# A four-layer graph network: GpSimd's products start later, and the last layer's rows are made inside layer three's edge loop

### What is the reference?

```python
x = _layernorm(x + layer0(x, ...))   # edges: gather, weight by a small MLP, mean over targets
x = _layernorm(x + layer1(x, ...))   # edge messages, summed by source, then a bilinear update per node
x = _layernorm(x + layer2(x, ...))   # as layer0, with cos(angle) * self + sin(angle) * conv
x = _layernorm(x + layer3(x, ...))   # as layer0, MLP with relu

# layer 2
f_s, f_v = lin1(node_input) * a ; gs, gv = f_s[edge_src], f_v[edge_src]   # the rows that are gathered
mid = segment_sum(edge_feat(gs, gv, edge_attr, mlp(edge_scalars)), edge_dst) / 4
angle = 0.1 * (mid_s @ lin3_w) / sqrt(96) * a
out2 = cos(angle) * self_connection + sin(angle) * conv(mid)
# layer 1, per node: products of two feature vectors, contracted with a weight
u0 = einsum('nu,nv,uvw->nw', xs, a0, Wu_ss) + einsum('nui,nvi,uvw->nw', xv, a1, Wu_vv) + ...
```

### What was edited?

In `bilinear`, POOL's vector products of block b wait until DVE has issued the comparisons of block b+1 (`read`) instead of DVE's own products of block b; one of DVE's two product groups goes to ACT. In layer 2's edge loop, the first 20 of 25 blocks get, at lags of 2 to 6 blocks, their angle, gated sum, normalisation, transposition, rows, self term and row store; ACT copies the rows out of PSUM. `publish(3)` and the stages before it handle the last five blocks alone. In layer 3's loop the last normalisation and the store of the output are done per block as well, all but the last three or four. Functions for the same in layer 0 exist, but `HEADS` leaves them out. More blocks are unrolled at the loops' start and end, and some semaphores are merged.

```diff
+EARLY = NB - U
+HEADS = (2,)
...
-                        pool.wait_ge(z["z_s"], b * 2 + 2)
+                        pool.wait_ge(z["read"], b + 2)
                         held()
                         for i in range(3):
...
                 read(0)
+                dve.sem_inc(z["read"], 1)
                 with dve.Fori(1, NB) as b:
                     outer(b - 1)
                     read(b)
+                    dve.sem_inc(z["read"], 1)
                     update(b - 1)
...
                     dve.wait_ge(z["ax"], b + 2)
-                    for p in range(2):
+                    for p in range(1):
...
                         act.wait_ge(z["zT_ps"], b * NG + 8)
                         act.sem_inc(go, 1)
-                        for p in (2, 3):
+                        for p in (1, 2, 3):
...
+    # ACT, layer 2's loop
+                        if l != 3 and early(l, b, 4 if l == 0 else 5):
+                            turned(b - (4 if l == 0 else 5))
                         if since(b, 1):
                             transposed(b - 1)
+                        if l == 2 and early(l, b, 3):
+                            sine(b - 3)
+                        if since(b, 3) if l == 3 else early(l, b, 3 if l == 0 else 4):
+                            root(b - (4 if l == 2 else 3))
+                        if since(b, 3) and (l == 3 or l in HEADS):
+                            nc.scalar.activation(small[:, 15, 4:5], blk_id[:, 0:1], FC[l]["act"])
...
+                    def rows(c):
+                        act.wait_ge(lsem["out_ps"], c + (vb + 1))
...
+                            a = av[:, ds(c, 1)]
+                            nc.scalar.activation(row_out[:, 0, 0:D], banks[7][:, 0:D], ACT.Copy, scale=a)
+                            nc.scalar.activation(self_all[:, ds(c, 1), :], banks[7][:, D:2 * D].unsqueeze(1), ACT.Copy,
+                                                 scale=a).then_inc(lsem["row"], 1)
...
+    # PE, layer 2's loop
+                        if since(b, 1) and l in HEADS:
+                            pe.wait_ge(nsem["conv"], past + b)
...
+                        if l != 3 and early(l, b, lag):
+                            turned(b - lag)
...
+                        if l != 3 and early(l, b, lag):
+                            rows(b - lag)
...
+    # DVE, layer 2's and layer 3's loops
+                        if l == 2 and early(l, b, 6):
+                            joined(b - 6)
+                        if since(b, 3) if l == 3 else early(l, b, 3 if l == 0 else 4):
+                            normalised(b - (4 if l == 2 else 3))
+                        if l == 2:
+                            if early(l, b, 3):
+                                gated(b - 3)
+                                variance(b - 3)
+                            if early(l, b, 2):
+                                angle(b - 2)
+                        elif since(b, 2):
+                            update(b - 2, l == 3 or early(l, b, 2))
...
+                    def gated(c):
...
+                        dve.wait_ge(lsem["ang_out"], c + 1)
+                        v.tensor_tensor(col(1), col(8), a, ALU.mult)
+                        step(v.tensor_tensor(col(3), col(9), col(9), ALU.mult))
+                        step(v.tensor_scalar(col(3), col(3), -2.0, 1.0, ALU.mult, ALU.add))
+                        step(v.tensor_tensor(col(0), col(3), a, ALU.mult))
+                        step(v.scalar_tensor_tensor(x, self_all[:, ds(c, 1), :], col(0), x, ALU.mult, ALU.add))
+                        step(v.scalar_tensor_tensor(x, conv_all[:, ds(c, 1), 0:D], col(1), x, ALU.mult, ALU.add))
+                        v.bn_stats(stats[:, ds(c, 1), :], x).then_inc(stats_sem, 1)
...
+    # between layer 2 and layer 3: the last five blocks alone
-                    v.tensor_tensor(self_all[:, :, :], self_all[:, :, :],
-                                    sm(0).unsqueeze(2).broadcast_to([P, NB, D]), ALU.mult)
+                    v.tensor_tensor(self_all[:, lo:NB, :], self_all[:, lo:NB, :],
+                                    sm(0).unsqueeze(2).broadcast_to([P, NB - lo, D]), ALU.mult)
...
+        def round_count(l):
+            return 1 if l - 1 in HEADS else NB // U
...
-            sp.wait_ge(final, NB)
-            sp.dma_start(out.rearrange("(b p) d -> p b d", p=P), x_all[:, :, :]).then_inc(out_done, 16)
-            sp.wait_ge(out_done, 16)
+            for c in range(NB - 4, NB):
+                store(c)
+            sp.wait_ge(out_done, 16 * NB)
```

More of the change, by code:

```diff
@@ L347, in rounds @@
             body(0, True)
-            with eng.Fori(1, n) as u:
-                body(u, False)
+            if not isinstance(n, int) or n > 1:
+                with eng.Fori(1, n) as u:
+                    body(u, False)
         credits = []
@@ L385, in gnn_kernel, with blocks, since, early @@
         chunks = {l: (128, 128, 128, 65 if l == 0 else 64) for l in FC}
[L387 to L391, removed]
+        def blocks(eng, body):
+            for b in range(U + 1):
+                body(b)
+            with eng.Fori(U + 1, NB - 3) as b:
+                body(b)
+            for b in range(NB - 3, NB):
+                body(b)
+        def since(b, k):
+            return not isinstance(b, int) or b >= k
+        def early(l, b, lag):
+            return l in HEADS and (not isinstance(b, int) or 0 <= b - lag < EARLY)
+        def round_count(l):
+            return 1 if l - 1 in HEADS else NB // U
+        def bodies(l):
+            done = sum(round_count(k) for k in range(l))
+            return round_count(l), U * done, done
+        def headed(l):
+            return EARLY * sum(h < l for h in HEADS)
         @block.sync
@@ L411, in publish, with body @@
             def publish(l):
-                with sp.Fori(0, NB // U) as u:
+                n, pb, sb_ = bodies(l)
+                def body(u, first):
                     for k in range(U):
-                        sp.wait_ge(psem["row"], NB * l + u * U + k + 1 + U)
+                        g = u * U + k + (0 if n > 1 else EARLY)
+                        sp.wait_ge(psem["row"], pb + u * U + k + 1 + U)
                         sp.sem_inc(go, 1)
@@ L418, in publish @@
                             sp.sem_inc(go, 1)
-                        sp.dma_start(table[l][ds((u * U + k) * P, P), :], row1[:, k, :] if l == 1 else row_out[:, k, :])\
+                        sp.dma_start(table[l][ds(g * P, P), :], row1[:, k, :] if l == 1 else row_out[:, k, :])\
                             .then_inc(psem["stored"][k], 16)
+                rounds(sp, n, body)
                 for k in range(U):
-                    sp.wait_ge(psem["stored"][k], 16 * (NB // U) * (l + 1))
+                    sp.wait_ge(psem["stored"][k], 16 * (sb_ + n))
+                if n == 1:
+                    sp.wait_ge(lsem["stored"], 16 * headed(l))
             publish(0)
@@ L467, in _, with store, block_edges @@
                     np_ = passes(sp)
-                    with sp.Fori(0, NB) as b:
+                    lag = 5 if l == 0 else 6
+                    def store(c):
+                        if l == 3:
+                            sp.wait_ge(final, c + 1)
+                            sp.sem_inc(go, 1)
+                            sp.dma_start(out[ds(c * P, P), :],
+                                         x_all[:, ds(c, 1), :].rearrange("p o d -> p (o d)")).then_inc(out_done, 16)
+                            return
+                        sp.wait_ge(lsem["row"], c + (headed(l) + 1))
+                        sp.sem_inc(go, 1)
+                        sp.dma_start(table[l + 1][ds(c * P, P), :], row_next if l == 0 else row_out[:, 0, :])\
+                            .then_inc(lsem["stored"], 16)
+                    def block_edges(b):
                         n = table_reg(sp, 0, b, MAXB)
@@ L478, in _ @@
                                     attributes(g0 + i, group, a)
+                        if l == 3:
+                            if since(b, 4):
+                                store(b - 4)
+                        elif early(l, b, lag):
+                            store(b - lag)
+                    blocks(sp, block_edges)
                     total = (table_reg(sp, 1, NB - 1, MAXB) + table_reg(sp, 0, NB - 1, MAXB)) * np_
@@ L684, in body @@
                         if l in (1, 2):
-                            nc.scalar.activation(x_all[:, ds(u * U + k, 1), :], xs[:, k:k + 1, :], ACT.Copy)\
+                            nc.scalar.activation(x_all[:, ds(g, 1), :], xs[:, k:k + 1, :], ACT.Copy)\
                                 .then_inc(q["back"], 1)
-                rounds(act, NB // U, body)
+                rounds(act, n, body)
             publish(0)
@@ L754, in convolved, with own, turned @@
                             .then_inc(nsem["conv"], 1)
-                    def block_edges(b, first):
+                    def own(c, turned):
+                        act.wait_ge(lsem["own_ps"], c + 1)
+                        if turned:
```

(164 more changed lines are left out.)

160 lines of the change are left out of this document (102 added, 58 removed).

### What does the profiler show before the change?

One profiled execution on the slowest core, in us unless ns is written; L12 is line 12 of the kernel. 1 busy time (PEld: TensorE's weight loads), 2 busy tenths in 40 slices (PEclk: granted clock), 3 DMA queues, 4 the chain that ended last, 5 costly groups with the idle time before them and its releaser, 6 DMA issues.

```text
span 5558.1 us, 112358 instructions
## 1 busy us (share of the span) xinstructions
PE 4209.9 (76%) x22938; PEld 2579.6 (46%) x22939; DVE 2985.4 (54%) x7492; ACT 1854.9 (33%) x6066; POOL 3423.9 (62%) x3399
## 2 busy tenths in 40 slices
PE   3788887887666666577777777788877688888887
PEld 2344444444555444455556553333333344544444
DVE  5566666553434333288888874444444544444444
ACT  1333333332222222133343442333333224443343
POOL 0777777735777777532323324777777547777776
PEclk9888899988777888799999987988998879999999
DMA  2323323322222222233323212222222222222222
GB/s 73 72 71 71 71 71 71 71 78 86 79 80 79 79 79 80 83 91 85 86 80 92 77 49 55 69 69 69 69 69 69 50 53 70 70 70 70 70 70 72
DMA packets 317015, 405.67 MB, mean 73 GB/s; under 512 B 124600, under 2 KB 227752, under 8 KB 316856
## 3 DMA queue, kind: packets, MB, share of 16 engines
q0 software_dynamic: 156288, 267.35, 18.6%
q1 hardware_dynamic: 155158, 135.00, 9.4%
q10 hardware_dynamic: 5538, 3.00, 0.2%
HBM read 319.26 MB, written 85.77 MB: 73 GB/s over the span
## 4 chain that ended last, share of the span: by engine, by line
issue 17%; POOL 17%; DVE 9%; PE 7%; DMA 5%; DVEq 1%; SPq 1%; POOLq 1%; ACT 0%; ACTq 0%
POOL gathered L582 17%; PE ps L1081 3%; DMA idx_slot<-in_src_t 3%; DVE upd L1372 3%; DVE attr L1342 2%; DVE agg_in L1362 2%; DMA gathered<-msgs 2%; PE ps L909 1%; PE ps L910 1%; PE ps L963 0%; SPq L435 0%; DVEq L338 0%; PE ps L931 0%; PE ps L890 0%; PE ps L1112 0%
## 5 line engine op out<-in xcount | busy, mean ns | idle before, releaser
L582 POOL DMA_INDIRECT gathered<-table,idx_slot x2448 | 2340.7, 956 | 1063.5 <-issue 1052.2
L772 ACT ACTIVATE ebuf<-ps,mask_k 128x96 f32<-128x96 f32 (+1 forms) x3030 | 752.7, 340 | 1060.2 <-PE ps L956 1043.7
L564 POOL DMA_INDIRECT msgs<-gathered,idx_slot x808 | 789.4, 977 | 363.5 <-issue 174.2
L963 PE MATMUL ps<-ebuf 128*128 128x448 f32 (+1 forms) x1512 | 804.9, 616 | 201.8 <-DVE ebuf L1494 88.3
L1518 DVE TENSOR_TENSOR ebuf<-ps,gathered 128x256 f32<-128x256 f32 x606 | 257.2, 424 | 1155.7 <-POOLq L580 1072.3
L945 PE MATMUL ps<-w,hidT 64*128 64x192 f32 (+1 forms) x4872 | 725.4, 362 | 4.7 <-ACT hidT L698 4.7
L945 PEld LDWEIGHTS ps<-w,hidT 64*128 64x128 f32 (+1 forms) x4872 | 539.1, 197 | 344.9 <-issue 268.9
L956 PE MATMUL ps<-ebuf 128*32 128x320 f32 x4848 | 460.0, 452 | 260.6 <-DVE ebuf L1528 260.6
L1523 DVE TENSOR_TENSOR ebuf<-ps,gathered 128x384 f32<-128x384 f32 x1212 | 613.3, 548 | 0.0
L613 POOL TENSOR_TENSOR aggT<-x_all,conv_all 128x1024 f32 x75 | 162.7, 2196 | 672.8 <-DVE ebuf L1353 656.8
L937 PE MATMUL ps<-attr,w 128*128 128x256 f32 (+1 forms) x1224 | 524.0, 511 | 40.0 <-DMA attr<-in_a8T 17.7
(11 more groups left out here) (301 smaller groups left out, 5048.0 us busy)
## 6 DMA issues: line engine op xcount, KB each, us to landing
gathered<-msgs SPq DMA_DIRECT2D x244, 322.0 KB, 2.9
gathered<-table,idx_slot POOLq DMA_INDIRECT x2448
ebuf<-table SPq DMA_DIRECT2D x202, 75.0 KB
msgs<-gathered,idx_slot POOLq DMA_INDIRECT x808, 2.4
table<-ebuf SPq DMA_DIRECT2D x25, 400.0 KB, 2.3
attr<-in_a16T SPq DMA_DIRECT2D x408, 16.0 KB
attr<-in_a8T SPq DMA_DIRECT2D x408, 8.0 KB
table<-row_out SPq DMA_DIRECT2D x75, 80.0 KB, 1.6
```

The lines of the kernel that those rows point to most:

```text
L564: pool.indirect_dma_start(msgs[:, :], bass.IndirectOffsetOnAxis(ap=idx_slot[:, s0:s0 + 1], axis=0), gathered[:, h, j, :], None).then_inc(q ...
L582: pool.indirect_dma_start(gathered[:, h, j, 0:D], None, table[l][:, :], bass.IndirectOffsetOnAxis(ap=idx_slot[:, h * BT + j:h * BT + j + 1 ...
L772: last = nc.scalar.activation(stage[:, a, c1:c1 + V * m].rearrange("p (m c) -> p m c", c=V), win_chunks[:, c0:c0 + step * (m - 1) + 1:step ...
L963: mm(ps_node[:, 0:wagg], s2[:, a, :], stage[:, a, 0:wagg], start=False, stop=False)\
```

### How fast was the old version?

| what | value |
|---|---|
| median of 3 runs | 5543.3 us (5534.24 to 5545.47) |
| the profiled execution, and its span | 5559.9 us, 5558.1 us |
| busy: PE, DVE, ACT, POOL | 76%, 54%, 33%, 62% |
| gathers of layers 0, 2, 3 (L582, POOL) | 2448, 956 ns each |
| one-hot comparisons of `bilinear` (L1342, DVE) | 244, mean 1469 ns |
| vector products of `bilinear` (L613, POOL) | 75, mean 2196 ns |
| chain that ended last: issue, POOL, DVE, PE, DMA | 17%, 17%, 9%, 7%, 5% |

### What happened to the run time?

The edit saved 3.0% of the run time.

The kernel took 5376.8 us (median of 4 runs, 5370.05 to 5382.45) against 5544.4 us before (median of 4 runs beside it): a ratio of 0.970, 95% interval 0.968 to 0.972. The profiled execution of after took 5376.0 us with a span of 5372.8 us, 185.3 us less than the span before. Which stretch holds these us isn't known.

The account below looks back on a forecast made before the run. DVE was taken to set the end of the bilinear stage, and POOL's gathers the layers' pace. Bilinear, gap, end and block work gave 5543 - 90 - 65 - 10 + 25 = 5403 us, range 5320 to 5490.

Parts of the forecast that it names:

- The slowing of the comparisons: Bilinear stage: DVE's comparisons take 2.2 us each beside POOL's products against 0.69 alone, losing about 190 us of DVE.
- That the update would hardly be slowed: Bilinear stage: DVE's update, its products reading one operand from PSUM, is hardly slowed by POOL's five operations beside it.
- the sign: Whole kernel: slower, about 5640 us, if POOL slows the update and block work stalls the gathers; chance 0.09.
- About half of the freed time comes back: Bilinear stage: of about 190 us lost, 90 us gained, as freed comparisons wait for message DMA and TensorE.
- POOL's late result: Bilinear stage: POOL's result may come 2 us late for TensorE's last contractions of a block.
- POOL's five operations of a block: Bilinear stage: moved beside DVE's update, they take about 12 us, by the 6.55 us for three.
- The product group moved to ACT: Bilinear stage: one product group goes to ACT, counted within the stage's 90 us gain.
- The gap between layers 2 and 3: Between the gathers of layers 2 and 3: 65 us saved, 14 whole-tensor operations, 6 statistics, 45 publish rounds.
- The price of the block work: Gather loops: hiding the moved work costs 25 us, read from layer 0's pace of 1.273 us against 1.254.
- The end of layer 3: After layer 3's gathers, the end of the kernel: 10 us gained.

### Why was the prediction right, and where its terms were off?

**The cause of the gain is the wait that moves POOL's vector products from beside DVE's comparisons to beside DVE's update.** With that wait alone put back, the kernel took 5495.4 us, ratio 0.990 against 0.970 for the whole change: about 112 of the change's 168 us. The comparisons' mean was 1469 ns before, 691 after and 1307 with the wait put back. The wait is worth nearly as much without the product group that moved to ACT: with that group left on DVE, it shortened layer 1's bilinear stage from 967.3 to 869.5 us.

*The slowing of the comparisons* was read rightly from three comparisons in 6.64 us beside three POOL products in 6.55: 190 us were put on it, and 352.9 - 166.7 = 186 us left DVE. The Trainium skill says, on its page "SBUF — State Buffer" in the section "Who interferes with whom", that a DVE instruction with two SBUF inputs contends with a GpSimd instruction that reads SBUF, while one with at most one SBUF input outside the two-port modes, or a tensor_reduce, does not. The traces agree: the comparisons (two inputs in SBUF) took 2.2 us beside POOL, and the update's products from PSUM (1222 ns) and its sums (2286 ns) did not change beside it.

*That the update would hardly be slowed* was an assumption in the prediction, and it decided the sign; the means stayed within 1 ns.

*About half of the freed time comes back*, as waits for message DMA and TensorE and by a late result of POOL: right in kind. Waits for messages rose by 96 us (68.1 to 163.8), waits for TensorE before the comparisons fell by 14. The stage gained 108.8 us where 90 were counted. POOL's late result was put at 2 us a block; DVE's wait for TensorE's last contraction rose by 13 us in 25 blocks (4.9 to 17.8, of which 9.7 in the last block). POOL itself ran faster away from the comparisons (a product 1923 ns against 2196, a sum 2369 against 2563, so 1.2 us a block), which fits the smaller delay; it wasn't isolated. POOL's five operations of a block, put at 12 us "by the 6.55 us for three", come to 10.9 by that figure and to 11.7 with the sums of 2.57 us that the trace of before shows; after the change they took 10.8.

*The product group moved to ACT* was counted inside the 90 us. It earns little: with it put back on DVE the kernel took 5386.3 us, ratio 0.9705, not to be told from the change, and the stage was 11 us longer in the trace. More than half of the 30 us that it took off DVE was waited for instead: 9 us more for messages, 10 more for TensorE's last contraction and 8 more before the node ids, against 11 less for TensorE before the comparisons. With the wait put back, moving the group even lengthened the stage (967.3 to 978.2 us), as POOL then started together with the making of the node ids.

*The gap between layers 2 and 3*, 65 us predicted, shrank by 64.2 (102.8 to 38.6). With the block work out of the loop again the gap was 101.9 us and the kernel took 5430.1 us, 47 us more by the ratios. The prediction let the gathers before the gap end at about 4389 us; the trace of before has them up to 4407.1. The sum did not use that figure.

*The price of the block work*, 25 us, was too high, and its mechanism was wrong; that it lay within 14 us of the measured 10.8 is luck. It was read from layer 0, whose slower pace (1.273 us per gather against 1.254 in layer 3) was put on DVE's work at each block. But in the trace of before, POOL waits between gathers as long in layer 0 as in layer 2 (248.5 us each); layer 0's gathers themselves are longer, 970 ns against 949, which is 17 us in 816 of them. With the block work added, layer 2's gathers kept 1.252 us per operation, with DVE's steps, two table loads of ACT (1283 ns each) and more TensorE work in every block; all of it hides. The measured 10.8 us are one stop of 11.33 us near the loop's end, where a store of rows that weren't ready stood in the load queue ahead of attributes and indices. The three kernels with the block work all have the stop, 11.3 to 11.7 us; the one without it has none, and its gathers took 1020.8 us. That the store's place alone makes the stop is read from the order in the queue and wasn't tried.

*The end of layer 3* was put at 10 us and gave 15.0 (25.5 to 10.5): 22 normalisations and most of the output's store now lie inside the loop. No kernel was run without this part, so that number is the traces' alone.

The prediction added up to 140 us, the traces to 185.3. Of the 45 us between, 19 are the stage of layer 1, 14 the block work, 5 the end, less 1 at the gap, and 8 are small changes in stretches that nobody had forecast. The medians moved by 168 us only, so 5403 us came within 26 us of the measured 5376.8, nearer than its terms.

### What carries over to other kernels?

When a DVE operation of fixed shape has two durations, look at what POOL does in the long ones, and move POOL's work beside DVE operations that keep their duration next to it: here these were products with one operand from PSUM and reductions, not comparisons of two operands in SBUF and not a tensor-scalar operation. That was one wait and 112 us, while taking 28 us of work off the same engine earned next to nothing. Work between two loops that is ready block by block can go into the loop before, if the loop waits for another engine; what it will cost there isn't told by the pace of another loop until the slower operations of that loop have been found. A store that waits for late work should not stand in the queue that feeds the loop's loads; this last is read from the order in the trace and wasn't tried.

### What did the runs show of the hardware that was not expected?

A DVE operation with one tensor input from SBUF, the making of the node ids (a tensor-scalar form, 128x128), also suffers beside POOL: it took 2021 ns on average where POOL's products started together with it, and 286 where they did not. The Trainium skill names tensor_scalar, where its operands allow a two-port mode, among the operations that can contend for the shared ports, in the same section of "SBUF — State Buffer". This run agrees. The slowing goes both ways: POOL's product took a median of 2352 ns before the change, beside the comparisons, and 1913 after it, beside the update; its sum took 2563 and 2369 ns on average.
